# A transformer layer with full attention: the parts of q and k laid out in DRAM by part instead of by head

## The chip, the cores and the metric

The kernel runs on one core of a Trainium2 chip. The metric is the time of one execution on the device, in microseconds (us). Three runs of the kernel before gave 714.35, 713.9 and 712.18 us, a median of 713.9 us. One more execution was taken with the profiler on: it lasted 712.87 us, of which 711.1 us lie between its first and last instruction (the span).

## The reference

Two sequences of 1024 tokens with 256 features go through one layer: a layer norm whose scale and shift come from a time step, attention with 16 heads of 16 features, and a gated feed-forward part of 1024 features. The score of every pair of tokens gets a bias that is read from memory, and masked keys are dropped. In short:

```
emb = silu(_sin_emb(timestep)) @ W_ada + b_ada
scale, shift = split(emb)
x = _ln(src) * (1 + scale) + shift
q, k, v = x @ Wq + bq, x @ Wk + bk, x @ Wv + bv        # 16 heads of 16 features
scores = einsum('bhqd,bhkd->bhqk', q / sqrt(16), k) + attention_bias   # (2, 16, 1024, 1024)
scores = where(src_mask, -inf, scores)
ctx = softmax(scores) @ v
x = x + (ctx @ Wo + bo)
h = _ln(x) * g2 + beta2
ff = h @ W1 + b1;  ff = ff * sigmoid(1.702 * ff)
return x + (ff @ W2 + b2)
```

The bias alone is 2 x 16 x 1024 x 1024 numbers of four bytes, 134 MB, and each is read once.

## The kernel before, in words

The program has three stages: the projections, the attention over 32 heads (16 heads of each of two sequences; the code calls them U units, u = 0 to 31), and the feed-forward part.

**Projections.** The 2048 tokens are taken in four groups k of 512. For each group, four blocks n of 128 features are computed: two of q, two of k, a block being eight heads of 16 features. To multiply q and k with bf16 operands and yet keep more digits, each float is cut into three bf16 parts that add up to it; ScalarE writes the first two parts, and VectorE or GpSimd the third, into `qk_parts`, a tile of 128 partitions with room for 4 blocks x 3 parts x 512 tokens. There are two such tiles, one of them named `odd_parts` (the other lies in `big`), for even and odd groups. From there SyncE's queue stores the parts to DRAM (`q_parts`, `k_parts`), each part of a block with a DMA of its own: 4 groups x 4 blocks x 3 parts are 48 stores of 128 x 512 elements. The same queue stores the normalised input with its bias to `x_dram`, four times.

**Attention.** A score tile is 128 queries x 1024 keys; a head has eight (t = 0 to 7). One matrix product over 128 rows does all the products of parts at once: `q_st` holds eight slices of 16 rows, each slice one part of q (parts 0, 1, 2, 0, 1, 2, 0, 1), and `k_st` holds the parts of k that these meet (0, 1, 0, 1, 0, 1, 2, 2). `load_stacks` (line 205 on) fills them from DRAM with seven DMAs for each head: three for q of 3, 3 and 2 parts (`Q_STACK`), four for k of 2, 2, 3 and 1 parts (`K_STACK`). A part of a head is 16 rows of 1024 elements, 2 KB each. Both stacks have two places, for even and odd heads.

The bias goes through `ring`, which has eight places, one for each tile t. A place goes round like this: the bias is loaded into it (line 205, 512 KB, one DMA), GpSimd adds the mask (line 665, all tiles but t = 6), VectorE adds the scores, with the sign turned, and takes the extreme of each row (line 704), ScalarE takes the exponential (line 746), TensorE transposes it (line 806), ScalarE and VectorE copy the transpose to `big` (lines 767 and 722), and the place is free for the bias of the next head. TensorE also computes the scores two tiles ahead (line 795) and multiplies the previous head's transposes by v (line 819).

**The order on SyncE's queue.** SyncE issues nearly all loads, in a fixed order. In a head it waits for a place of the ring to come free (`pt_ready`), issues the bias load of the next head into it, and after tile 5 issues the seven loads of the stacks that the head after that one needs. The next bias loads, of tiles 6 and 7, stand behind these seven on the queue. TensorE waits for the stacks (`stacks_in`) only before the first scores of their head. In the projection stage the stores of a block are issued when its third part is ready (`part3_ready`); the loads of the first two heads' stacks and the first bias loads of head 1 stand between the stores. ScalarE, TensorE and SyncE wait for stored parts by `parts_saved`, whose targets `stored_parts` counts.

Of the kernel before, what the change touches and what calls it, by code (L numbers as in the profile page):

```python
# [28 lines left out]
B, S, D, H, F = 2, 1024, 256, 16, 1024  # L29
HD = D // H  # L30
U = B * H
T = S // P
DC = D // P
# [3 lines left out]
GN = GT * P  # L37
# [7 lines left out]
PARTS = 3  # L45
# [23 lines left out]
BF16 = mybir.dt.bfloat16  # L69
# [6 lines left out]
def layer_kernel(nc, a, out):  # L76


    q_parts = nc.dram_tensor("q_parts", (U, PARTS, HD, S), BF16, kind="Internal").ap()

    k_parts = nc.dram_tensor("k_parts", (U, PARTS, HD, S), BF16, kind="Internal").ap()
    x1_dram = nc.dram_tensor("x1_dram", (B, S, D), F32, kind="Internal").ap()

    ctx = ExitStack()
    with ctx:
# [3 lines left out]
        def sem(name):  # L89
            return ctx.enter_context(nc.semaphore(name))  # L90
# [16 lines left out]
        def as_chunks(name):  # L107
            return a[name].rearrange("(c p) n -> p c n", p=P)
# [33 lines left out]
        def carve(*shape, dt=F32):  # L142

            n = int(np.prod(shape)) // {U8: 4, BF16: 2}.get(dt, 1)
            flat = big_words[:, taken[0]:taken[0] + n]
            taken[0] += n
            assert taken[0] <= 2 * T * S
            if dt != F32:
                flat = flat.bitcast(dt)
            if len(shape) == 1:  # L150
                return flat
            names = "abc"[:len(shape)]
            sizes = dict(zip(names[1:], shape[1:]))
            return flat.rearrange(f"p ({' '.join(names)}) -> p {' '.join(names)}", **sizes)
# [14 lines left out]
        qk_parts = [carve(QK, PARTS, GN, dt=BF16), odd_parts]  # L169
# [24 lines left out]
        parts_saved = [[sem(f"parts_saved{s}_{n}") for n in range(QK)] for s in range(2)]  # L194
# [8 lines left out]
        def load_bias(sp, u, t):  # L203

            sp.dma_start(ring[:, t, :], a["bias"][u, t * P:(t + 1) * P, :]).then_inc(bias_in[t], 16)

        def load_stacks(sp, u, parity):

            for src, dst, stack in ((q_parts, q_st, Q_STACK), (k_parts, k_st, K_STACK)):
                for slot, first, end in stack:  # L210
                    rows = slice(slot * HD, (slot + end - first) * HD)
                    sp.dma_start(dst[rows, parity, :], src[u, first:end, :, :].rearrange("a d s -> (a d) s"))\
                      .then_inc(stacks_in[parity], 16)

        def stored_parts(groups):

            return 16 * PARTS * groups

        def b_qk(n):

# [41 lines left out]
        @block.sync  # L262
        def _(sp):
            for dst, src in early_loads:

                sp.dma_start(dst, src, allow_slow_non_contiguous=True).then_inc(early_in, 16)

            def load_x(b):
                sp.dma_start(x1[:, b, :, :], a["x"][b, :, :].rearrange("(t p) d -> p t d", p=P))\
                  .then_inc(x_in_ready[b], 16)  # L270

            def load_mask(b):
                sp.dma_start(mask_u8[b], a["mask"][b, :, :].rearrange("(t p) k -> p t k", p=P))\
                  .then_inc(mask_in[b], 16)

            load_x(0)
            sp.dma_start(w_ada, as_chunks("W_ada")).then_inc(w_ada_in, 16)
            for dst, src in const_loads:
                sp.dma_start(dst, src, allow_slow_non_contiguous=True).then_inc(consts_in, 16)
            load_x(1)  # L280
            load_mask(0)

            def store_x1(k):
                b, g = divmod(k, NG)
                sp.wait_ge(x1_b_o_ready, k + 1)
                sp.dma_start(x1_dram[b, g * GN:(g + 1) * GN, :].rearrange("(c p) d -> p c d", p=P),
                             x1_b_o[:, :, :]).then_inc(x1_saved, 16)

            store_x1(0)
            load_mask(1)  # L290
            for k in range(B * NG):
                b, g = divmod(k, NG)
                if k + 1 < B * NG:
                    store_x1(k + 1)
                if k == NG:

                    for s in range(2):
                        for n in range(QK):
                            sp.wait_ge(parts_saved[s][n], stored_parts(NG // 2))
                    load_stacks(sp, 0, 0)  # L300
                if k == NG + 1:
                    load_stacks(sp, 1, 1)
                for n in range(QK):

                    if k == B * NG - 1:

                        sp.wait_ge(pt_ready[1], T + n + 1)
                        load_bias(sp, 1, n)
                    sp.wait_ge(part3_ready[b], QK * g + n + 1)
                    dst = (q_parts, k_parts)[n // DC]  # L310
                    first_head = b * H + (n % DC) * (H // DC)
                    for part in range(PARTS):
                        sp.dma_start(dst[first_head:first_head + H // DC, part, :, g * GN:(g + 1) * GN],
                                     qk_parts[k % 2][:, n, part, :]).then_inc(parts_saved[k % 2][n], 16)

        @block.gpsimd
        def _(pool):
# [14 lines left out]
        def _(act):  # L332
# [37 lines left out]
            for k in range(B * NG):  # L370
                b, g = divmod(k, NG)
                for n in range(QK):
                    act.wait_ge(qk_ready, QK * k + n + 1)
                    if k >= 2:
                        act.wait_ge(parts_saved[k % 2][n], stored_parts(k // 2))
                    act.activation(qk_parts[k % 2][:, n, 0, :], banks[:, 2 + n % 2, :], ACT.Identity,
                                   bias=b_qk(n)).then_inc(part1_ready, 1)
                    if n > 0:
                        second_part(k, n - 1)
                    convert_mask(MASKS_BESIDE * k + n, MASKS_BESIDE * k + n + 1)  # L380
                if g == 0 and b + 1 < B:
                    deviation(b + 1)
                if k + 1 < B * NG:
                    copy_xT(k + 1)
                second_part(k, QK - 1)
                convert_mask(MASKS_BESIDE * k + QK, MASKS_BESIDE * (k + 1))
                for t in range(HALF, T if k == 0 else HALF):
                    load_bias(act, 0, t)
                if k == B * NG - 2:

                    act.activation(e_neg, e_neg, ACT.Exp)
# [249 lines left out]
        @block.sync  # L641
        def _(sp):
            def head(u, parity, ahead=True, first=0):
                for t in range(first, T):

                    sp.wait_ge(pt_ready[1], T + T * u - T + t + 1)
                    load_bias(sp, u, t)
                    if t == 5 and ahead:

                        sp.wait_ge(scores_ready, T * u)  # L650
                        load_stacks(sp, u + 1, 1 - parity)

            head(1, 1, first=QK)
            for s in range(2):
                for n in range(QK):
                    sp.wait_ge(parts_saved[s][n], stored_parts(NG * B // 2))
            head_pairs(sp, 2, U - 2, head)
            head(U - 2, 0)
            head(U - 1, 1, ahead=False)
# [631 lines left out]
```

## Time and profile before

| | |
|---|---|
| median of three runs | 713.9 us |
| profiled execution | 712.87 us |
| its span | 711.1 us |
| its mean granted TensorE clock | 0.997 of full speed |
| moved by DMA | 172.58 MB, 68445 packets |
| attention stage | about 70 us to 590 us of the span |

Times are counted from the start of the span. An engine's busy time is given beside its share of the span; idle time before an instruction is put down to what released it. The share of the DMA engines is a mean over the core's 16 engines: 0.50 can be all of them half the time or half of them all the time. In the table of stretches, the last three columns are TensorE's granted clock, that share, and the rate in GB/s.

### The profile page before, as it was taken

What the parts mean: (1) busy time and instruction counts of PE and PEld (TensorE: products, weight loads), DVE (VectorE), ACT (ScalarE), POOL (GpSimd) and SP (SyncE); (2) the same over time, 40 slices, a digit from 0 to 9 for tenths busy, and PEclk for the clock granted to TensorE, in tenths of its full rate; (3) what the DMA queues carried; (4) which work ended last, traced back from release to release, by engine and by line L of the source; (5) the groups of instructions that cost most, each with busy time, mean ns of one, the idle gap of its engine ahead of it and who ended that gap; (6) DMA issues with size and microseconds to landing.
All of it is one profiled execution on the core that took longest, in us unless ns stands there. A gap on an engine that the chain in (4) does not pass through costs nothing.

```text
span 711.1 us, 17423 instructions
## 1 busy us (share of the span) xinstructions
PE 670.8 (94%) x5640; PEld 469.3 (66%) x5640; DVE 548.8 (77%) x1005; ACT 576.9 (81%) x824; POOL 558.6 (79%) x290
## 2 busy tenths in 40 slices
PE   3779879999999999999999999999999998899997
PEld 1444646666666666666666666666666667789897
DVE  6985858888888888888888888888888886576431
ACT  2678768999989999999899899998999986877550
POOL 2327969999988999998999999998999945283590
PEclk9999999999999999999999999999999999999999
DMA  8886699989999989999999899999999960000001
GB/s 273 272 301 204 224 329 299 305 290 294 298 316 294 311 285 299 303 274 311 301 315 298 295 290 306 293 287 307 316 298 293 296 209 2 1 0 30 31 1 60
DMA packets 68445, 172.58 MB, mean 243 GB/s; under 512 B 9409, under 2 KB 26305, under 8 KB 68417
## 3 DMA queue, kind: packets, MB, share of 16 engines
q1 hardware_dynamic: 66304, 164.86, 71.8%
q10 hardware_dynamic: 1152, 4.19, 1.6%
q0 software_dynamic: 960, 3.15, 1.3%
q8 instruction: 17, 0.28, 0.2%
q14 instruction: 12, 0.09, 0.0%
HBM read 161.69 MB, written 10.49 MB: 242 GB/s over the span
## 4 chain that ended last, share of the span: by engine, by line
POOL 43%; PE 36%; issue 8%; DVE 5%; DMA 4%; ACT 3%; SPq 1%; POOLq 0%; DVEq 0%; ACTq 0%
POOL ring L665 41%; PE banks L806 10%; PE banks L1220 6%; PE banks L1206 5%; PE banks L795 5%; PE banks L819 5%; DMA big<-in_mask 2%; PE banks L1183 1%; DVE big L722 1%; DMA ring<-in_bias 1%; PE banks L792 1%; DMA x_dram<-x_b_o 1%; POOL x_b_o L679 1%; DVE ring L704 1%; POOL big L685 1%
## 5 line engine op out<-in xcount | busy, mean ns | idle before, releaser
L665 POOL TENSOR_TENSOR ring<-ring,neg_mask 128x1024 f32<-128x1024 f32 x224 | 472.5, 2145 | 36.4 <-DMA ring<-in_bias 36.4
L704 DVE CUSTOM_DVE_ANT_0 ring<-banks,ring 128x1024 f32<-128x1024 f32 x256 | 312.2, 1220 | 74.6 <-issue 57.4
L746 ACT ACTIVATE ring<-ring,neg_max 128x1024 f32<-128x1024 f32 x256 | 294.8, 1151 | 41.6 <-DVE neg_max L704 34.5
L806 PEld LDWEIGHTS banks<-ident,ring 128*128 128x128 f32 x2048 | 235.8, 140 | 70.1 <-DVE big L722 16.1
L806 PE MATMUL banks<-ident,ring 128*128 128x128 f32 x2048 | 268.8, 274 | 6.7 <-ACT ring L746 2.6
L767 ACT ACTIVATE big<-banks 128x512 f32<-128x512 f32 x320 | 181.9, 589 | 12.0 <-PE banks L806 12.0
L795 PE MATMUL banks<-k_st,q_st 128*128 128x512 bf16 x512 | 153.3, 381 | 3.5 <-DVE big L505 1.5
L819 PE MATMUL banks<-big,v_st 128*32 128x256 f32 x2048 | 136.4, 385 | 0.0
L722 DVE COPY big<-banks 128x512 f32<-128x512 f32 x192 | 131.0, 682 | 2.0 <-PE banks L806 2.0
L819 PEld LDWEIGHTS banks<-big,v_st 128*32 128x32 f32 x2048 | 53.8, 109 | 43.5 <-issue 21.0
L795 PEld LDWEIGHTS banks<-k_st,q_st 128*128 128x128 bf16 x512 | 42.3, 98 | 51.9 <-DVE neg_max L704 37.5
L955 POOL TENSOR_TENSOR gated_lo<-unsplit,gated_hi 128x512 fp32r<-128x512 f32 x32 | 41.1, 1296 | 42.6 <-ACT gated_hi L1025 41.5
L1123 DVE SCALAR_TENSOR_TENSOR unsplit<-banks,cols,sig 128x512 f32<-128x512 f32 x32 | 23.7, 750 | 16.3 <-ACT sig L1020 16.2
L550 PE MATMUL banks<-big 128*128 128x512 f32 x64 | 29.7, 604 | 5.7 <-DVE big L505 4.8
L1020 ACT ACTIVATE sig<-banks,cols 128x512 f32<-128x512 f32 x32 | 21.9, 689 | 13.3 <-PE banks L1206 13.2
L550 PEld LDWEIGHTS banks<-big 128*128 128x128 f32 x64 | 11.4, 190 | 21.7 <-issue 11.0
L679 POOL TENSOR_TENSOR x_b_o<-ctx_all,b_o_row 128x1024 f32<-128x1024 f32 x4 | 9.4, 2358 | 20.8 <-DMA x_dram<-x_b_o 12.6
L1134 DVE TENSOR_TENSOR v_all<-banks,v_all 128x512 f32<-128x512 f32 x8 | 5.5, 690 | 26.1 <-PE banks L1220 21.3
L1025 ACT ACTIVATE gated_hi<-unsplit 128x512 fp32r<-128x512 f32 x32 | 20.0, 625 | 3.3 <-DVE unsplit L1123 3.3
L1206 PE MATMUL banks<-hT_hi,w_hi 128*128 128x512 f32 x64 | 20.0, 394 | 1.6 <-DVE unsplit L1123 1.6
L704 DVE DVE_READ_ACCUMULATOR2_ANT neg_max<- 128x1 f32 x256 | 21.2, 83 | 0.0
L356 ACT ACTIVATE neg_mask<-big 128x1024 bf16<-128x1024 uint8 x16 | 16.6, 1051 | 4.1 <-DMA big<-in_mask 4.1
(126 smaller groups left out, 546.4 us busy)
## 6 DMA issues: line engine op xcount, KB each, us to landing
ring<-in_bias SPq DMA_DIRECT2D x248, 512.0 KB, 5.0
q_st<-q_parts SPq DMA_DIRECT2D x64, 96.0 KB, 4.3
ring<-in_bias ACTq DMA_DIRECT2D x8, 512.0 KB, 6.6
k_st<-k_parts SPq DMA_DIRECT2D x64, 64.0 KB, 4.2
k_st<-k_parts SPq DMA_DIRECT2D x32, 96.0 KB, 4.2
ctx_all<-in_x SPq DMA_DIRECT2D x2, 1024.0 KB, 8.3
big<-in_mask SPq DMA_DIRECT2D x2, 1024.0 KB, 13.0
w<-in_W POOLq DMA_DIRECT2D x2, 1024.0 KB, 7.6
```

The lines of the kernel that those rows point to most:

```text
L550: last = nc.tensor.matmul(banks[:, 2 + n % 2, :], w[:, kc, c * P:(c + 1) * P], xT[k % 2][:, kc, :], start=(kc == 0), stop=(kc == DC - 1))
L665: pool.tensor_tensor(ring[:, t, :], ring[:, t, :], neg_mask[:, bass.ds(u // H, 1), t, :].rearrange("p o k -> p (o k)"), ALU.add).then_inc( ...
L704: nc.vector.tensor_tensor_reduce(out=ring[:, t, :], in0=banks[:, s:s + 2, :].rearrange("p b n -> p (b n)"), in1=ring[:, t, :], scale=-1.0, ...
L722: nc.vector.tensor_copy(pts[parity][:, HALF:T, t * P:(t + 1) * P], banks[:, pt_bank(1, t), :].rearrange("p (k q) -> p k q", k=HALF))\
L746: act.activation(ring[:, t, :], ring[:, t, :], ACT.Exp, scale=-1.0, bias=neg_max[:, parity, t:t + 1]).then_inc(probs_ready, 1)
L767: act.activation(pts[parity][:, half * HALF:(half + 1) * HALF, t * P:(t + 1) * P], banks[:, pt_bank(half, t), :].rearrange("p (k q) -> p k ...
L795: last = nc.tensor.matmul(banks[:, s + c, :], q_st[:, parity, t * P:(t + 1) * P], k_st[:, parity, c * 512:(c + 1) * 512], start=t not in P ...
L806: last = nc.tensor.transpose(banks[:, pt_bank(half, t), k * P:(k + 1) * P], ring[:, t, kt * P:(kt + 1) * P], ident[:, :])
L819: last = nc.tensor.matmul(banks[VW * j:VW * (j + 1), 6, 0:QW], v_st[:, parity, kt, :], pts[parity][:, kt, j * QW:(j + 1) * QW], start=(kt ...
L955: pool.tensor_tensor(gated_lo[g][:, f, :], unsplit[:, f % STAGED, :], gated_hi[g][:, f, :].bitcast(F32), ALU.subtract)\
L1206: last = nc.tensor.matmul(banks[:, f % UP_BANKS, :], (w_1_hi, w_1_lo)[left][:, kc, f * P:(f + 1) * P], (hT_hi, hT_lo)[right][b][:, DC * g ...
L1220: last = nc.tensor.matmul(banks[:, UP_BANKS + i, j * D:(j + 1) * D], (gated_hi[g], gated_lo[g])[left][:, f, t * P:(t + 1) * P], (w_2_hi, w ...
```

## The change

The DRAM tensors `q_parts` and `k_parts` change from [head, part, row, key] to [part, head, row, key]. In the projection stage the three parts of a block now go out with one DMA, which has 128 rows (8 heads x 16 rows) as its outer dimension, then 3 parts, then 512 keys; 16 such stores take the place of 48, and `stored_parts` counts 16 for each group of 512 tokens in place of 48. The loads of the stacks read the same slices, seven for each head with the same sizes and destinations, but the parts of one head no longer lie next to each other in DRAM: between two parts of a head lie 32 heads.

```diff
-    q_parts = nc.dram_tensor("q_parts", (U, PARTS, HD, S), BF16, kind="Internal").ap()
+    q_parts = nc.dram_tensor("q_parts", (PARTS, U, HD, S), BF16, kind="Internal").ap()
-    k_parts = nc.dram_tensor("k_parts", (U, PARTS, HD, S), BF16, kind="Internal").ap()
+    k_parts = nc.dram_tensor("k_parts", (PARTS, U, HD, S), BF16, kind="Internal").ap()
...
-                    sp.dma_start(dst[rows, parity, :], src[u, first:end, :, :].rearrange("a d s -> (a d) s"))\
+                    sp.dma_start(dst[rows, parity, :], src[first:end, u, :, :])\
                       .then_inc(stacks_in[parity], 16)
...
-            return 16 * PARTS * groups
+            return 16 * groups
...
-                    for part in range(PARTS):
-                        sp.dma_start(dst[first_head:first_head + H // DC, part, :, g * GN:(g + 1) * GN],
-                                     qk_parts[k % 2][:, n, part, :]).then_inc(parts_saved[k % 2][n], 16)
+                    sp.dma_start(dst[:, first_head:first_head + H // DC, :, g * GN:(g + 1) * GN]
+                                 .rearrange("p h d s -> (h d) p s"),
+                                 qk_parts[k % 2][:, n, :, :]).then_inc(parts_saved[k % 2][n], 16)
```

The order of instructions changes on SyncE's queue alone. This is the piece from the projection stage, the second group of tokens and what follows it; the sizes are those of the side that is written, `big` holds the first tile of parts, and x2 or x6 counts equal instructions in a row:

```order
 L286 DMA x_dram<-x_b_o 128x4x256
-L313 DMA q_parts<-odd_parts 8x16x512 x6
-L313 DMA k_parts<-odd_parts 8x16x512 x6
+L312 DMA q_parts<-odd_parts 128x3x512 x2
+L312 DMA k_parts<-odd_parts 128x3x512 x2
 L286 DMA x_dram<-x_b_o 128x4x256
```

Twelve stores became four; the written side of a store began with a dimension of 8 (the heads) and begins with one of 128.

This is the piece inside the loop over the heads, the stacks of the head after next, on the same queue (`ISA` is register arithmetic for the address):

```order
 L205 DMA ring<-in_bias 128x1024
 L212 ISA
-L212 DMA q_st<-q_parts 48x1024 x2
-L212 DMA q_st<-q_parts 32x1024
-L212 DMA k_st<-k_parts 32x1024 x2
-L212 DMA k_st<-k_parts 48x1024
+L212 DMA q_st<-q_parts 48x1x1024 x2
+L212 DMA q_st<-q_parts 32x1x1024
+L212 DMA k_st<-k_parts 32x1x1024 x2
+L212 DMA k_st<-k_parts 48x1x1024
 L212 ISA
 L212 DMA k_st<-k_parts 16x1024
```

The seven loads stand where they stood. Their written side keeps its 48 or 32 rows. The side that is read was one block of 48 or 32 rows of 1024 and is now 3 x 16 x 1024 or 2 x 16 x 1024, by the line of the code above; the last load, of one part, is 16 x 1024 on both sides as before.

## Rows read from the trace of the kernel before

**Rows 1.** The page: busy time and share of each engine.

```profile
PE 670.8 (94%) x5640; PEld 469.3 (66%) x5640; DVE 548.8 (77%) x1005; ACT 576.9 (81%) x824; POOL 558.6 (79%) x290
```

**Rows 2.** Stretches: busy us by engine, then clock, DMA share, GB/s.

```profile
110.00:210.00 100.00, 98.76 (x928) 66.17 (x927) 86.10 (x154) 90.42 (x127) 95.69 (x46) 1.00 0.93 295
310.00:410.00 100.00, 99.70 (x941) 66.70 (x933) 85.06 (x150) 90.78 (x128) 92.32 (x44) 1.00 0.93 299
```

**Rows 3.** SyncE's queue, two heads: start us, us, what was issued.

```profile
286.13 12.18 SPq L205 DMA_DIRECT2D ring<-in_bias  x8
298.51 1.26 SPq L212 DMA_DIRECT2D q_st<-q_parts  x3
299.87 1.80 SPq L212 DMA_DIRECT2D k_st<-k_parts  x4
301.92 12.23 SPq L205 DMA_DIRECT2D ring<-in_bias  x8
...
317.75 12.19 SPq L205 DMA_DIRECT2D ring<-in_bias  x8
```

**Rows 4.** The page's DMA issues: count, KB each, median us to landing.

```profile
ring<-in_bias SPq DMA_DIRECT2D x248, 512.0 KB, 5.0
q_st<-q_parts SPq DMA_DIRECT2D x64, 96.0 KB, 4.3
k_st<-k_parts SPq DMA_DIRECT2D x64, 64.0 KB, 4.2
...
q_parts<-odd_parts SPq DMA_DIRECT2D x12, 128.0 KB
k_parts<-odd_parts SPq DMA_DIRECT2D x12, 128.0 KB
```

**Rows 5.** GpSimd's waits, whole span: us in total, times, longest us.

```profile
POOL ring L665 <- DMA ring<-in_bias: 36.4, 34, 2.2
```

**Rows 6.** SyncE's queue in the projection stage.

```profile
52.23 0.47 SPq L286 DMA_DIRECT2D x_dram<-x_b_o  x1
52.75 5.15 SPq L313 DMA_DIRECT2D q_parts<-odd_parts  x6
57.94 3.91 SPq L313 DMA_DIRECT2D k_parts<-odd_parts  x6
```

**Rows 7.** Stretches of the projection stage.

```profile
46.00:48.00 2.00, 2.00 (x14) 1.82 (x13) 0.70 (x2) 1.64 (x3) 0.25 (x1) 1.00 0.57 180
48.00:50.00 2.00, 2.00 (x10) 1.46 (x8) 1.98 (x2) 2.00 (x4) 2.00 (x1) 1.00 0.53 180
...
54.00:56.00 2.00, 1.75 (x4) 0.68 (x4) 1.96 (x6) 2.00 (x4) 0.00 (x0) 1.00 0.91 306
56.00:58.00 2.00, 1.62 (x4) 0.68 (x4) 2.00 (x5) 2.00 (x4) 0.00 (x0) 1.00 0.54 176
58.00:60.00 2.00, 2.00 (x14) 1.63 (x13) 1.44 (x3) 1.80 (x4) 1.78 (x1) 1.00 0.54 185
```

**Rows 8.** Stretches within a head: stack loads moving, then bias loads alone.

```profile
302.00:303.20 1.20, 1.15 (x15) 0.25 (x8) 1.06 (x3) 1.09 (x2) 1.20 (x1) 1.00 0.95 222
305.00:307.00 2.00, 2.00 (x26) 1.13 (x24) 2.00 (x5) 1.43 (x3) 2.00 (x2) 1.00 0.99 385
```

**Rows 9.** GpSimd's waits between 30 and 108 us.

```profile
POOL x_b_o L679 <- DMA x_dram<-x_b_o: 12.6, 2, 8.1
...
POOL ring L665 <- DMA ring<-in_bias: 8.1, 6, 2.0
```

**Rows 10.** Stretches around the one slow stretch of TensorE's clock.

```profile
600.00:605.00 5.00, 2.65 (x25) 2.44 (x24) 3.84 (x8) 3.33 (x7) 0.00 (x0) 1.00 0.00 0
605.00:608.40 3.40, 3.40 (x19) 3.40 (x18) 2.18 (x8) 3.40 (x7) 0.00 (x0) 0.50 0.00 0
```

## The prediction

> **What bounds the kernel now.** I read the shares of the engines first, then the attention stage by stretches, then SyncE's queue, because the change touches only DMAs. TensorE is the busiest engine [rows 1], and in the attention stage it is busy 99 to 100 us of 100, with GpSimd at 92 to 96 [rows 2]: these two pace the heads. A head takes 15.8 us (317.75 - 301.92, and 301.92 - 286.13 gives the same [rows 3]). The DMA engines are the third to look at: their mean share there is 0.93 at 295 to 299 GB/s [rows 2]. They are not the bound, but not far from it: GpSimd waits 34 times for a bias load, 36.4 us in all [rows 5], about once a head.
>
> The bytes agree. A head loads 8 x 512 KB of bias [rows 4] and the stacks' 16 parts (8 of q, 8 of k) of 32 KB, 512 KB. Spread evenly, each of 16 DMA engines carries 64 rows of 4 KB (262 kB) and 16 rows of 2 KB (33 kB), 295 kB in 15.8 us or 18.7 GB/s; 16 times that is 299 GB/s, as measured. So the reader is to see two things: the stage has no room for more work on a DMA engine than about 7 parts in 100, and it has this little room on each engine, not on their mean.
>
> **Which engines a copy uses.** The trace has a kind of DMA whose outer dimension is small: the 48 stores of parts, whose written side is 8 x 16 x 512. While little but these is moving, the DMA share stands at 0.53 to 0.57 with 176 to 185 GB/s [rows 7]; the store to `x_dram`, with 128 outer rows, was issued at 52.23 [rows 6] and while it moves the share goes to 0.91. The stores were issued at twelve in 9 us [rows 6] and were always in arrears, so 0.54 is not 16 engines half idle; it is eight engines full. And since two stores in arrears still fill only eight, they are the same eight each time. The page also gives no landing time for exactly these stores, and gives one for the loads [rows 4], as if fewer than 16 completions came. I read from this that a DMA is dealt out by its outer dimensions: 8 against 128 gives eight engines, 48 against 48 gives sixteen.
>
> The loads of the stacks become 48 rows written against 3 x 16 rows read, and 32 against 2 x 16. By the same dealing they run on three and on two engines, always the same ones, in shares of 16 rows. The Trainium skill, "DMA: Bandwidth & Descriptors", section "Why a DMA increments its semaphore by 16 and not by 1", states this as a rule: the number of engines is the largest number up to 16 that divides the slowest dimension of both sides, and on this kind of queue they are the lowest-numbered ones. By that rule, the trace agrees: 8 and 128 give 8, and 0.54 of 16 is 8.6.
>
> **The change part by part.**
>
> Stores, 48 to 16. They now have 128 outer rows on both sides and so use all engines, and SyncE issues 16 in place of 48; the old ones cost 3.91 us for six [rows 6], 0.65 us each. What it can give is in the waits of this stage: GpSimd waits 12.6 us for the `x_dram` stores, which share the engines with the parts, and 8.1 us for the first bias loads of head 1, issued between the stores [rows 9]. Only a part is behind the stores; bounds are 0 and 20.7 us, and I take 8 us, about the second of the two rows.
>
> Issue of the loads: seven as before, about 3.1 us a head (1.26 + 1.80 [rows 3]). Cost 0.
>
> Loads of the stacks, the term that decides. Count the rows on the first engine, for one head: six loads of two or three parts put 16 rows on it each, the last load (16 rows against 16) puts one, 97 rows of 2 KB or 199 kB, where there were 33 kB. The second engine gets the same, the third 3 x 16 + 1 = 49 rows, the thirteen others one row each (97 + 97 + 49 + 13 = 256, all of them). The bias adds its 262 kB on every engine. The first two engines then carry 461 kB for each head.
>
> Price of these bytes. An engine's best rate: with bias loads alone in motion 385 GB/s at share 0.99 is 24.3 GB/s for a busy engine [rows 8]. Its mean rate in the stage: 299 / (16 x 0.93) = 20.1 GB/s [rows 2]. For rows of 2 KB: while the stack loads move it is 222 / (16 x 0.95) = 14.6 GB/s [rows 8]; the stores, also on few engines, make 185 / (16 x 0.54) = 21.4 GB/s with rows of 1 KB [rows 7]. The bias part is 262 / 24.3 = 10.8 us at least and 262 / 20.1 = 13.0 us at most; an engine that always has work queued is nearest to the first row, so 10.8. The stack part is between 199 / 24.3 = 8.2 us and 199 / 14.6 = 13.6 us. Neither the stores (alone on few engines) nor the present loads (all engines into few partitions at once) are quite the case; halfway between their rates, 18.0 GB/s, it is 11.0 us. Sum: 21.8 us of work on the first engine for each head, with ends at 19.0 and 26.6.
>
> Does it lie beside other work? All of it lies beside the 15.8 us of the compute engines, and what is over shows: 21.8 - 15.8 = 6.0 us a head. A bias tile is complete only when its share on the first engine has landed, and the loads of tiles 6 and 7 stand behind the seven stack loads on the queue [rows 3]. The ring's eight places are one head of work, so a burst of 11 us alone could be ridden out; but the sum is over 15.8 us in every head, the reserve is used up in two or three heads, and from then on the first engine is never idle and sets the pace. Behind a late bias tile wait GpSimd, then VectorE, ScalarE and TensorE, in this order, and SyncE, which gets its ring places later. The stacks themselves come in time: they are issued a head before they are used and stand ahead of the bias tiles that everybody waits for.
>
> Thirty bursts (for heads 2 to 31) lie in the loop: 30 x 6.0 = 180 us. Those of heads 0 and 1 lie in the projection stage; head 0's stacks now need some 11 us to land in place of 4.3 [rows 4] while TensorE waits for them, which costs up to 7 us and eats most of the 8 us of the stores. I put the two at 0 to -3 us together. TensorE will stand idle several microseconds in each head. After 5 us in which it was busy only 2.65 it ran 3.4 us at half its clock, 1.2 in place of 2.4 GHz [rows 10]. That would cost up to 1.7 us a head; I count 0, since it falls beside the surplus of the first DMA engine, and 1.7 x 30 = 51 us if that cover is gone.
>
> Sum against the profiled execution: 712.9 + 180 - 3 = 890 us; the runs' median of 713.9 stands 1 us above that execution, less than I can resolve.
>
> **Rivals.**
>
> A: the loads stay on all engines, because the 48 rows of the written side alone decide. Then only the stores count: 712.9 - 8 = 705 us, faster. For it: the written side is unchanged. Against it: in the stores the SBUF side has 128 partitions and the DRAM side 8 heads, and they ran on eight; there the small side won. It decides as soon as the first engine's work stays under 15.8 us. The Trainium skill, same page, section "Rules for kernel authors", advises coalescing many small transfers into one large; by that rule alone this is the case that comes.
>
> B: three and two engines, but other ones for each load. The load evens out over a head, no engine goes over 15.8 us, and only a burst in one place is left; between 705 and 716 us, I say 710. Against it: the stores in arrears kept to eight.
>
> C: dealing allows only some numbers, and three becomes one. Then the first engine has 48 rows of each of three loads, 16 of each of three and one: 193 rows, 395 kB, 22.0 us at 18.0 GB/s; with 10.8 us that is 32.8 us a head, 712.9 + 30 x 17.0 = 1223 us. For it: the trace shows only 8 and 16.
>
> **How the numbers follow.** Forecast 0.85, A 0.08, B 0.03, C 0.04. The forecast's own ends are 712.9 + 30 x (19.0 - 15.8) = 809 and 712.9 + 30 x (26.6 - 15.8) = 1037 us. The upper end needs both high prices at once; the lower one needs every row at the best rate, which the thirteen less loaded engines make possible. I let the range run from 800 to 985 us; A and B lie below it, C above, with a little of the forecast on top. A difference under 0.3% can't be told from none here. Faster: A and most of B, 0.10; same 0.01; slower 0.89.
>
> **What would show it.** After: a head of 20 to 23 us on SyncE's queue; DMA share down from 0.93 to about 0.6 with 200 to 240 GB/s; TensorE at 70 to 80 us busy of 100, with stretches at half clock; GpSimd's waits for bias loads at 100 us or more; stack loads landing in 8 us or more; in the projection stage shares near 1.0 while parts are stored, and landing times for the new stores but none for stack loads of two or three parts. I am wrong on the step of the engines if the head stays at 15.8 us; wrong on the price if shares fall but the head is outside 19.0 to 26.6.

## The result and the profile after

The changed kernel takes 874.7 us (median of four runs, 868.7 to 875.6) against 713.5 us, a ratio of 1.2237 with a 95% interval of 1.221 to 1.2263. The forecast was 890 us, in a range of 800 to 985. The profiled execution spans 872.9 us.

The page of the changed kernel, its engines and the DMA issues (columns as in rows 1 and 4):

```profile
PE 702.3 (80%) x5576; PEld 477.0 (55%) x5640; DVE 553.2 (63%) x1005; ACT 581.1 (67%) x824; POOL 557.4 (64%) x290
...
ring<-in_bias SPq DMA_DIRECT2D x248, 512.0 KB, 11.8
q_st<-q_parts SPq DMA_DIRECT2D x64, 96.0 KB
...
k_st<-k_parts SPq DMA_DIRECT2D x64, 64.0 KB
```

Every engine does the work it did, over a longer span. A bias load lands 11.8 us after its issue in place of 5.0 [rows 4], and the stack loads have lost their landing time, as the old stores had none.

The attention stage by stretches, in the changed kernel; the last four rows lie in one head, three while SyncE issues stack loads and one while it issues bias loads:

```profile
110.00:210.00 100.00, 79.00 (x695) 50.79 (x705) 66.54 (x117) 70.06 (x98) 72.72 (x35) 0.97 0.70 219
310.00:410.00 100.00, 78.15 (x689) 50.04 (x696) 62.98 (x110) 67.03 (x94) 66.92 (x32) 0.97 0.72 226
...
407.00:409.00 2.00, 1.09 (x8) 0.86 (x8) 0.62 (x1) 1.31 (x3) 2.00 (x2) 1.00 0.25 90
409.00:411.00 2.00, 0.68 (x3) 0.20 (x4) 1.15 (x3) 1.35 (x2) 2.00 (x2) 1.00 0.17 68
411.00:413.00 2.00, 2.00 (x24) 1.25 (x26) 1.73 (x4) 1.55 (x3) 2.00 (x2) 1.00 0.14 53
417.00:419.00 2.00, 2.00 (x25) 1.17 (x24) 1.74 (x4) 1.53 (x3) 2.00 (x2) 1.00 1.03 298
```

TensorE is busy 78 to 79 us of 100 where it was busy 99 to 100 [rows 2]. The DMA share is down to 0.70: the queue was not short of work, most engines were. Within a head the reader sees it at once. For six microseconds the share is 0.25, 0.17, 0.14; of 16 engines that is 4.0, 2.7 and 2.2, where three and two were forecast. Then the next bias loads are issued, and all engines are busy. A mean of 0.70 hides both. What these few engines still move is not the stack loads alone: of the 124 packets of data from 407 to 413 us, 82 are rows of 4 KB, bias loads issued before the burst that have not landed yet, and 42 are rows of 2 KB. The first engines are that far behind the others, and they never catch up: in no stretch of 1 us between 110 and 550 us are fewer than 2.05 engines busy.

SyncE's queue in the changed kernel, two heads, and the waits of GpSimd and VectorE for bias loads (us in total, times, longest):

```profile
404.22 2.41 SPq L212 DMA_DIRECT2D q_st<-q_parts  x3
406.74 6.23 SPq L212 DMA_DIRECT2D k_st<-k_parts  x4
413.22 12.27 SPq L205 DMA_DIRECT2D ring<-in_bias  x8
...
434.56 12.22 SPq L205 DMA_DIRECT2D ring<-in_bias  x8
...
455.95 12.83 SPq L205 DMA_DIRECT2D ring<-in_bias  x8
```

```profile
POOL ring L665 <- DMA ring<-in_bias: 200.7, 32, 10.2
...
DVE ring L704 <- DMA ring<-in_bias: 103.2, 30, 7.1
```

A head takes 21.3 to 21.4 us here. GpSimd waits about once a head, as before, but 6.3 us each time in place of 1.1 [rows 5]; VectorE waits for the one tile that GpSimd does not mask, 3.4 us each time. And there is something that I had not forecast: issuing the seven stack loads holds SyncE for 2.41 + 6.23 = 8.6 us in place of 3.1 [rows 3]. The eight bias loads between two bursts take 12.3 us as before. So 12.3 + 8.6 and small gaps also make a head of 21.3. That is a rival explanation, and the experiments had to part the two. Not all of the 8.6 us is a backlog. In the projection stage, where no bias load is queued ahead, the same seven loads take 2.37 + 2.52 = 4.9 us to issue; only the other 3.7 us come with the full engines:

```profile
61.12 2.37 SPq L212 DMA_DIRECT2D q_st<-q_parts  x3
63.54 2.52 SPq L212 DMA_DIRECT2D k_st<-k_parts  x4
```

The projection stage of the changed kernel while parts are stored, beside rows 7:

```profile
54.00:56.00 2.00, 2.00 (x5) 0.68 (x4) 1.96 (x6) 1.92 (x4) 0.00 (x0) 1.00 1.02 347
```

A stretch in which only part stores are moving now fills all engines at 347 GB/s (the `x_dram` store issued before them landed at 53.7 us). Before, such stretches had 0.54 and 180.

### The profile page after: what moved, and what is told of

Read it like the earlier page. It is cut to its first block and busy times, and to the rows that moved or that the text cites. A ratio compares the mean times of both kernels' runs of the same rounds, so it can differ in the third digit from the quotient of the medians.

```text
span 872.9 us, 17327 instructions
## 1 busy us (share of the span) xinstructions
PE 702.3 (80%) x5576; PEld 477.0 (55%) x5640; DVE 553.2 (63%) x1005; ACT 581.1 (67%) x824; POOL 557.4 (64%) x290
## 5 line engine op out<-in xcount | busy, mean ns | idle before, releaser
L806 PE MATMUL banks<-ident,ring 128*128 128x128 f32 x2048 | 283.2, 283 | 55.3 <-ACT ring L746 35.1
L806 PEld LDWEIGHTS banks<-ident,ring 128*128 128x128 f32 x2048 | 242.1, 145 | 136.3 <-DVE big L722 58.7
L795 PE MATMUL banks<-k_st,q_st 128*128 128x512 bf16 x479 | 149.9, 390 | 81.6 <-DVE neg_max L704 72.7
L819 PE MATMUL banks<-big,v_st 128*32 128x256 f32 x2048 | 144.1, 402 | 0.0
L795 PEld LDWEIGHTS banks<-k_st,q_st 128*128 128x128 bf16 x512 | 40.3, 98 | 137.0 <-DVE neg_max L704 100.1
L819 PEld LDWEIGHTS banks<-big,v_st 128*32 128x32 f32 x2048 | 56.0, 112 | 47.4 <-issue 26.8
L550 PE MATMUL banks<-big 128*128 128x512 f32 x64 | 31.5, 637 | 4.8 <-DVE big L505 4.0
L550 PEld LDWEIGHTS banks<-big 128*128 128x128 f32 x64 | 12.1, 200 | 21.4 <-issue 11.8
L1134 DVE TENSOR_TENSOR v_all<-banks,v_all 128x512 f32<-128x512 f32 x8 | 5.5, 690 | 26.1 <-PE banks L1220 21.3
L1206 PE MATMUL banks<-hT_lo,w_hi 128*128 128x512 f32 x64 | 19.8, 390 | 0.0
## 6 DMA issues: line engine op xcount, KB each, us to landing
ring<-in_bias SPq DMA_DIRECT2D x248, 512.0 KB, 11.8
```

Of the source, the lines that this page charges most:

```text
L550: last = nc.tensor.matmul(banks[:, 2 + n % 2, :], w[:, kc, c * P:(c + 1) * P], xT[k % 2][:, kc, :], start=(kc == 0), stop=(kc == DC - 1))
L795: last = nc.tensor.matmul(banks[:, s + c, :], q_st[:, parity, t * P:(t + 1) * P], k_st[:, parity, c * 512:(c + 1) * 512], start=t not in P ...
L806: last = nc.tensor.transpose(banks[:, pt_bank(half, t), k * P:(k + 1) * P], ring[:, t, kt * P:(kt + 1) * P], ident[:, :])
L819: last = nc.tensor.matmul(banks[VW * j:VW * (j + 1), 6, 0:QW], v_st[:, parity, kt, :], pts[parity][:, kt, j * QW:(j + 1) * QW], start=(kt ...
L1206: last = nc.tensor.matmul(banks[:, f % UP_BANKS, :], (w_1_hi, w_1_lo)[left][:, kc, f * P:(f + 1) * P], (hT_hi, hT_lo)[right][b][:, DC * g ...
```

## The experiments

The theories in the expectations: E, the first DMA engine has more work for each head than the compute engines; Q, SyncE is held by the stack loads and the bias loads behind them go out late; L, the parts lie far apart in DRAM and are slow to read. Each kernel was timed against the kernel before on the same chip. "Head" below is the mean time of a head, from the issue of the first bias load of head 2 to that of head 31, over 29 heads: before (557.3 - 97.8) / 29 = 15.85 us, changed (712.8 - 97.1) / 29 = 21.23 us.

| kernel | median us | ratio to before, 95% | head us |
|---|---|---|---|
| changed kernel | 874.7 | 1.2237 (1.221 to 1.2263) | 21.23 |
| loads dealt by rows | 708.9 | 0.9928 (0.9911 to 0.9945) | 15.86 |
| all loads by part | 730.1 | 1.0214 (1.019 to 1.0239) | 16.44 |
| 48 stores | 867.3 | 1.2145 (1.2123 to 1.2167) | 21.02 |
| loads apart | 897.4 | 1.2599 (1.2554 to 1.2643) | 22.03 |
| before, parts padded by a row | 875.6 | 1.2226 (1.2173 to 1.2278) | 20.99 |
| stack loads on ScalarE's queue | 909.2 | 1.2725 (1.2688 to 1.2761) | 22.50 |
| q by part | 742.6 | 1.0391 (1.0344 to 1.0437) | 16.76 |
| k mostly by part | 778.0 | 1.0888 (1.0828 to 1.0947) | 18.16 |
| by rows, 48 stores | 709.8 | 0.9954 (0.9935 to 0.9972) | 15.82 |
| by rows, loads apart | 708.3 | 0.9938 (0.9917 to 0.9959) | 15.86 |

**Loads dealt by rows, the rest of the change kept.**

```diff
+GROUPED = ((0, 3, 0), (3, 3, 1), (6, 2, 2))
...
-            for src, dst, stack in ((q_parts, q_st, Q_STACK), (k_parts, k_st, K_STACK)):
...
+            for slot, n, k_part in GROUPED:
+                rows = slice(slot * HD, (slot + n) * HD)
+                sp.dma_start(q_st[rows, parity, :], q_parts[0:n, u, :, :].rearrange("p d s -> d p s"))\
...
+                             k_parts[k_part:k_part + 1, u, :, :].rearrange("p d s -> d p s")
+                             .broadcast_to([HD, n, S]))\
```

> The changed kernel, with its DRAM layout and its 16 stores, but the stack loads read 16 rows outermost and the parts inside (16 x 3 x 1024 in place of 3 x 16 x 1024), so the rows of a slice are dealt over all 16 engines; q and k are paired as k part 0 with q parts 0 to 2, k part 1 with q parts 0 to 2, k part 2 with q parts 0 and 1, which are the same eight products, in six loads for each head. Theory E (the first DMA engine has more work per head than the compute engines): that work falls from 461 to 295 kB, a head takes 15.8 us again, and what is left is the gain of the stores, 700 to 710 us. Theory Q (SyncE is held while it issues the stack loads, 8.6 us in place of 3.1, and the bias loads behind them are late on every engine): the same, as nothing fills up. Theory L (parts lie far apart in DRAM, and that makes the reads slow): 850 us or more, since the layout is unchanged.

Measured: 708.9 us, head 15.86. The side that is read is 16 x 3 x 1024 in place of 3 x 16 x 1024, from the same DRAM tensor, and the whole loss is gone. This excludes L. It is also faster than the kernel before, by 0.7%. Its page has landing times again for all stack loads and for the new stores:

```profile
q_st<-q_parts SPq DMA_DIRECT2D x64, 96.0 KB, 4.2
...
q_parts<-odd_parts SPq DMA_DIRECT2D x4, 384.0 KB, 5.4
```

**The kernel before, with one unused row behind each part.**

```diff
-    q_parts = nc.dram_tensor("q_parts", (U, PARTS, HD, S), BF16, kind="Internal").ap()
+    q_parts = nc.dram_tensor("q_parts", (U, PARTS, HD + 1, S), BF16, kind="Internal").ap()
...
-                    sp.dma_start(dst[rows, parity, :], src[u, first:end, :, :].rearrange("a d s -> (a d) s"))\
+                    sp.dma_start(dst[rows, parity, :], src[u, first:end, 0:HD, :])\
```

(`k_parts` and the stores follow.)

> The kernel before, with its 48 stores over eight engines, and with its DRAM order [head, part, row, key], but with one unused row after the 16 of every part. Parts of a head still lie side by side (34 KB apart), but a load can no longer be read as one block of 48 rows: it is 3 x 16 or 2 x 16, as in the changed kernel. Theory E (the outer dimension of 3 or 2 sends the load to three or two engines): a head takes 21.2 us as in the changed kernel, 713.9 + 30 x 5.4 = 876 us, plus or minus 12. Theory L (the parts lie 1 MB apart and are slow to read): no change, 714 us.

Measured: 875.6 us, head 20.99. This is the change's whole loss without the change: old order, old 48 stores, parts side by side. Only the outer dimension of the read went from 48 or 32 rows to 3 or 2 parts. With the experiment above this settles that the loss comes from the outer dimension of the read side and not from the new order in DRAM. By which way it costs the time, E or Q, the next experiments and the landing times have to say.

**The changed kernel with 48 stores.** The three parts of a block go out one by one again, each 128 x 512.

```diff
+                    for part in range(PARTS):
+                        sp.dma_start(dst[part, first_head:first_head + H // DC, :, g * GN:(g + 1) * GN]
+                                     .rearrange("h d s -> (h d) s"),
+                                     qk_parts[k % 2][:, n, part, :]).then_inc(parts_saved[k % 2][n], 16)
```

> The changed kernel with one store for each part again, 48 in place of 16, each of 128 x 512 over all engines; loads as changed. Theory E and theory Q: the loads decide, 865 to 885 us, within 1% of the changed kernel (874.7 us). If the number of stores were what made the kernel slower or held it back, this differs from it by more than 1%.

Measured: 867.3 us. The number of stores is no part of the loss. That it comes out 0.8% below the changed kernel, with intervals that do not touch, is not explained; most of the difference is in the heads (21.02 against 21.23), after the stores are long done.

**Stack loads apart.** One behind each of seven bias loads, in place of a burst.

```diff
                     load_bias(sp, u, t)
-                    if t == 5 and ahead:
...
-                        load_stacks(sp, u + 1, 1 - parity)
+                    if t < 4 and late:
+                        load_stacks(sp, u, parity, [t])
+                    if t >= 5 and ahead:
...
+                        load_stacks(sp, u + 1, 1 - parity, [t - 1])
```

> The changed kernel with its seven stack loads on three and two engines, but not in one burst: one stands behind each of the bias loads of tiles 5, 6, 7 and of tiles 0 to 3 of the next head. The bytes on every engine are unchanged. Theory E: the first engine still has 461 kB a head, at the 21.6 GB/s of the changed kernel 21.3 us, so 860 to 885 us. Theory Q: no burst fills the queue, SyncE issues each load in 0.4 us and a head takes 16 to 17 us, 720 to 755 us.

Measured: 897.4 us, head 22.03. SyncE's queue in this kernel:

```profile
404.13 0.34 SPq L205 DMA_DIRECT2D ring<-in_bias  x1
404.66 0.34 SPq L214 DMA_DIRECT2D k_st<-k_parts  x1
406.55 0.34 SPq L205 DMA_DIRECT2D ring<-in_bias  x1
407.18 0.78 SPq L214 DMA_DIRECT2D q_st<-q_parts  x1
```

No stack load takes more than 0.8 us to issue now, and yet the head is not shorter but longer. Q expected 720 to 755 us. But E's own range, 860 to 885 us, was missed too: the same bytes cost 0.8 us a head more. GpSimd now waits 130 times instead of 32, and TensorE has a wait that the changed kernel does not have at all, 4.4 us in every head, for the last of the stack loads:

```profile
POOL ring L669 <- DMA ring<-in_bias: 211.6, 130, 5.7
...
PE banks L799 <- DMA k_st<-k_parts: 133.2, 30, 8.8
```

The edit did more than spread the loads. It also put the last of them behind tile 3 of the next head, and behind the backlog of the first engines it lands some 9 us after its issue (412.35 to 421.24), when TensorE already wants it. While TensorE waits, no ring place comes free, SyncE has nothing to issue, and even the first engines run dry for a moment:

```profile
424.00:425.00 1.00, 1.00 (x5) 0.53 (x4) 0.69 (x1) 0.95 (x1) 1.00 (x2) 0.50 0.05 18
```

A share of 0.05 is 0.8 of one engine. In the changed kernel there is no such stretch; here 18 of 440 have fewer than 1.7 engines busy. The extra 0.8 us has a likely cause in this; that it is the whole of it is not shown. And since the kernel is held by a new wait, it is weaker evidence against Q than its time suggests.

**Stack loads on ScalarE's queue.**

```diff
-                    if t == 5 and ahead:
-
-                        sp.wait_ge(scores_ready, T * u)
-                        load_stacks(sp, u + 1, 1 - parity)
...
+                    if t == T - 1 and stacks:
+                        act.wait_ge(scores_ready, T * u + T)
+                        load_stacks(act, u + 2, parity)
```

> The changed kernel, but the seven stack loads of heads 2 to 31 are issued on ScalarE's queue, at about the same time as before; SyncE's queue in the loop holds bias loads alone. The bytes on every DMA engine are the same. Theory E: the first engine still has 461 kB a head, at least 21.2 us, so 865 to 905 us (the upper part if packets of both queues take turns, as when the loads were spread). Theory Q (bias loads are late because SyncE is held behind the stack loads): SyncE is free, 715 to 760 us.

Measured: 909.2 us, head 22.50, just above E's range and far from Q's. ScalarE is now the one that is held:

```profile
403.31 2.33 ACTq L212 DMA_DIRECT2D q_st<-q_parts  x3
405.74 2.71 ACTq L212 DMA_DIRECT2D k_st<-k_parts  x4
408.50 0.60 ACT L766 ACTIVATE big<-banks 128x512 f32<-128x512 f32 x1 [4.26 <-issue]
```

ScalarE stands behind its own DMA issues for 4.26 us here, and in all 142.6 us in 30 times. Most of that is the plain price of these loads: a burst takes 5.6 us on the mean, against 4.9 us with no bias loads queued ahead. The chain of the attention stage runs through ScalarE's issues for 23% of the time, so they account for this kernel's being slower than the changed one at least in part. SyncE is free and the time does not fall, against Q; but a new hold took the place of the old one, and by itself this kernel does not part E from Q. The kernels below do.

**Less on the first engine, in two steps.** With q loaded part by part the first engine has 57 rows of 2 KB for each head, with most of k part by part 70, in the changed kernel 97.

```diff
+                    step = 1 if src is q_parts else end - first
...
+                    step = end - first if src is q_parts or slot == 0 else 1
```

(The first line is q by part, the second k mostly by part; each load then takes `step` parts.)

> The changed kernel, with q's stack loaded part by part (eight loads of 16 rows, over 16 engines) and k's four loads as changed. The first engine has 8 + 49 = 57 rows of 2 KB, 117 kB, with the bias 379 kB. The changed kernel moves 461 kB in 21.2 us, 21.7 GB/s. Theory E, if the time goes with the bytes on the fullest engine: 17.5 us a head, 713.9 - 5 + 30 x 1.6 = 757 us, between 740 and 775. If any load on few engines costs a head the same, it would be above 820; if only the number of rows per load counts and not the sum, above 820 too.

> The changed kernel, with q's three loads and the first of k's as changed, and the other six parts of k loaded one by one over 16 engines. The first engine has 48 + 16 + 6 = 70 rows of 2 KB, 143 kB, with the bias 405 kB. Theory E, at 21.7 GB/s: 18.7 us a head, 713.9 - 5 + 30 x 2.85 = 794 us, between 775 and 815, and above the kernel with 57 rows by 30 to 45 us.

Measured: 742.6 and 778.0 us, heads 16.76 and 18.16, both in their ranges and 35 us apart. The first bias load behind each burst in the kernel with 70 rows (these heads, 17.2 and 17.5 us, are shorter than its mean), and GpSimd's waits in it:

```profile
400.43 10.75 SPq L205 DMA_DIRECT2D ring<-in_bias  x8
...
417.65 10.98 SPq L205 DMA_DIRECT2D ring<-in_bias  x8
...
435.13 10.15 SPq L205 DMA_DIRECT2D ring<-in_bias  x7
```

```profile
POOL ring L667 <- DMA ring<-in_bias: 105.5, 32, 5.0
```

From 70 to 97 rows it is 55.3 kB more and 21.23 - 18.16 = 3.07 us more: 18.0 GB/s. From 57 to 70 rows, 26.6 kB and 1.40 us: 19 GB/s. Carried back from the changed kernel at 18.0 GB/s, 199 kB of stack rows are 11.0 us and leave 10.2 us for the bias. The 57-row point stands less firmly, as the next experiment shows, and because its first engines have idle moments (8 of 440 stretches of 1 us with fewer than 1.7 engines busy).

**All loads by part.** Sixteen loads of 16 rows for each head, all on 16 engines.

```diff
+                    for part in range(first, end):
+                        at = (slot + part - first) * HD
+                        sp.dma_start(dst[at:at + HD, parity, :], src[part, u, :, :])\
```

> The changed kernel, but each stack load of two or three parts is issued as that many loads of one part, 16 rows against 16 rows: 16 loads for each head in place of 7, all on 16 engines. Theory E: 295 kB on each engine, 15.8 us a head, 700 to 725 us, a little lost where bias tiles 6 and 7 stand behind 16 issues of 0.37 us. Theory Q (the time that SyncE needs for the stack loads adds to the head one for one, 12.3 us + issue): 16 x 0.37 = 5.9 us makes 18.5 us a head, 713 + 30 x 2.7 = 795 us.

Measured: 730.1 us, head 16.44, outside both ranges (700 to 725 and 795). The DMA share is 0.80 to 0.81 in the attention stage, and no engine has more than 295 kB a head. The queue in this kernel, and GpSimd's waits:

```profile
404.08 3.67 SPq L213 DMA_DIRECT2D q_st<-q_parts  x8
407.85 3.62 SPq L213 DMA_DIRECT2D k_st<-k_parts  x8
...
POOL ring L666 <- DMA ring<-in_bias: 52.5, 41, 3.6
```

The issues take 7.3 us, 4.2 more than before, and cost 0.6 us a head: not one for one, as Q had it, but not nothing, as E had it. This is the run that excludes Q as the cause of the long heads: SyncE is held nearly as long as in the changed kernel (7.3 against 8.6 us), 12.3 + 7.3 would be 19.6 us, and the head takes 16.44. Behind the hold the eight bias loads go out in 8.0 and 8.8 us in place of 12.3. The kernel with q by part issues for 6.4 us, so up to about 0.6 us of its 0.9 us over 15.85 can be issue time. The kernel with 70 rows issues for 5.9 us, less than these two, and yet takes 18.16; there the engine decides.

**By rows, with 48 stores, and by rows, loads apart.** The first is the store loop shown above on the kernel dealt by rows; the second:

```diff
+                    if t == 1 and late:
+                        load_stacks(sp, u, parity, [2])
+                    if t in (5, 7) and ahead:
...
+                        load_stacks(sp, u + 1, 1 - parity, [(t - 5) // 2])
```

> The kernel with loads dealt by rows (e1_rows, 708.9 us, ratio 0.9928), but with 48 stores of one part, each over all 16 engines. If its gain comes from the stores using 16 engines in place of eight: again about 709 us. If it comes from SyncE issuing 16 stores in place of 48, which lets the first bias loads of head 1 out earlier: 712 to 714 us, no gain over the kernel before.

> The kernel with loads dealt by rows, with its six stack loads in three pairs behind the bias loads of tiles 5 and 7 and of tile 1 of the next head, in place of one burst behind tile 5. On 16 engines no engine is full, so spreading should neither cost what it cost on three engines (2.6%) nor gain much: TensorE is busy 99.7 us of 100. 706 to 711 us. If spreading as such is what cost 22 us there (more issues between bias loads), it costs here too: above 715 us.

Measured: 709.8 and 708.3 us. The intervals of the two kernels with 16 and with 48 stores overlap (0.9911 to 0.9945, 0.9935 to 0.9972), so whether the gain comes from fewer stores or from stores on all engines is not settled; most of it is there with 48. Loads apart cost nothing on 16 engines, so issuing them between bias loads costs nothing as such. It is not quite the same order as in the kernel with loads apart on three: the last pair goes out behind tile 1 and not tile 3, and TensorE hardly waits for stacks here (1.9 and 1.4 us in all).

## Why the prediction was right, and where it was not

**Which engines a copy uses: right.** Six microseconds at shares of 0.25 to 0.14 show the two or three engines, the padded kernel shows that the outer dimension alone does it, and the kernel dealt by rows that it is undone by the order of two dimensions. By the rule of the Trainium skill ("DMA: Bandwidth & Descriptors", section "Why a DMA increments its semaphore by 16 and not by 1") the largest common divisor up to 16 of 16 and 48 is 16, of 3 and 48 is 3: both runs agree. I had also read the missing landing times as a mark of such loads. The profile leaves them out for the one-part load of k too, which shares its semaphore with the others, so the mark seems to belong to the group and not to the single load.

**The sum for a head: right, and term by term: 21.8 forecast and 21.23 measured.** The landing times of the bias loads show both terms, because a tile is complete only when the slowest engine has done its share. From the tile 6 behind a burst to the tile 5 before the next, the eight bias tiles of the changed kernel land in a row, one each 1.32 us; then none lands for 12.0 us. In one head they land at 426.1, 427.4, 428.6, 430.1, 431.3, 432.5, 433.8 and 435.3 us, and the next at 447.5; GpSimd starts again right behind the second of a row, the tile 7 it has waited for, and masks seven tiles without a pause:

```profile
406.07 14.72 POOL L665 TENSOR_TENSOR ring<-ring,neg_mask 128x1024 f32<-128x1024 f32 x7 [6.69 <-DMA ring<-in_bias]
427.41 14.72 POOL L665 TENSOR_TENSOR ring<-ring,neg_mask 128x1024 f32<-128x1024 f32 x7 [6.62 <-DMA ring<-in_bias]
```

Over 27 heads the mean is 8 x 1.32 = 10.5 us of bias, 25 GB/s on the slowest engine, and 12.0 - 1.3 = 10.7 us of stack rows, 18.6 GB/s; the terms forecast were 10.8 and 11.0. The straight line through the kernels with 70 and 97 rows gives 10.2 and 11.0, and the one with 57 rows lies on it (10.2 + 117 / 18.0 = 16.7, measured 16.76) with the reserves named above. That the first engine is never idle fits as well: two engines are busy in every stretch, though the trace does not say which two. The 18.0 GB/s was a choice halfway between two rows, 14.6 and 21.4, of which neither was the case; that it came out so near is luck in part.

One reading that the prediction starts from does not hold: that a share of 0.93 leaves a DMA engine room for about 7 parts in 100 more. At these prices the kernel before has 10.5 + 33 / 18.6 = 12.3 us of work on each engine in a head of 15.85 us, by estimate, so the room was over a fifth. The sum did not use that reading.

**Issue of the loads at cost 0: wrong.** They hold SyncE 8.6 us, not 3.1: 4.9 us because a load on three or two engines takes longer to issue even where no bias load is queued ahead, and 3.7 us because these engines are behind. In the changed kernel it made no difference that a run shows: the first engines have work at all times, so a bias load issued earlier would only have waited there. But the cost was there, and the step as put was false. Where the engines have room, as in the kernel with loads by part, issue time does cost something (0.6 us a head), and where the issuer does other work, as ScalarE does, it is paid.

**Stores, 8 us: mis-sized.** The kernel dealt by rows gains 5.0 us (0.72%). Of my two rows only the second gave: GpSimd's wait for the `x_dram` stores stayed at 12.9 us, and its wait for bias loads up to 108 us fell from 8.1 us [rows 9] to 3.6:

```profile
POOL x_b_o L683 <- DMA x_dram<-x_b_o: 12.9, 2, 8.9
...
POOL ring L669 <- DMA ring<-in_bias: 3.6, 4, 2.4
```

**TensorE's clock beside other work: right.** In the changed kernel the granted clock is 0.97 in the attention stage; in the padded one it is 0.91 to 0.93, with a head no longer than there:

```profile
110.00:210.00 100.00, 78.87 (x658) 48.94 (x650) 61.19 (x107) 65.00 (x91) 64.88 (x32) 0.93 0.72 229
310.00:410.00 100.00, 86.09 (x717) 54.56 (x717) 66.71 (x118) 72.06 (x100) 72.94 (x35) 0.91 0.74 225
```

So stretches at 1.2 GHz were not what set the time, and the 51 us were not paid.

**The count of heads and the end.** 29 heads at 5.38 us are 156 us of the 161.2 between the medians; the rest lies behind the first bias load of head 31 (160.1 us are left from there in place of 153.8). Up to the first bias load of head 2 the changed kernel is 0.65 us ahead, within the 0 to 3 us that the prediction gave to the stores and head 0's stacks together. I had forecast 30 x 6.0 - 3 = 177 us. The excess of a head was put at 6.0 us and is 5.4: over 30 heads that is 18 us too much, about the 15 us by which 890 is over. The share of the DMA engines was put at about 0.6 and is 0.70 to 0.72: the shares of the bias stretches are near 1.0 at 298 GB/s, where I had counted with 385.

**Rivals.** A (all engines) is out by the shares; its time, 705 us, is nearly what the kernel dealt by rows reaches at 708.9. B (other engines for each load) is out, since the load did not even out. C (one engine) is out, at 1223 us.

**Open.** How much of the 0.8 us a head that loads apart cost on three engines is TensorE's wait for the last stack load, and how much of the ScalarE kernel's loss is its held issues; no run takes either away alone. Why a head is 0.2 us shorter with 48 stores. Why the rate of the first engines is lower for rows of 2 KB than of 4 KB; no run changes the length of a row.

## What to carry to other kernels

Before a DRAM layout is changed, look at the access on both sides of every copy that touches it, not only of the one that is to get better: the outermost dimension of either side decides over how many engines the copy is dealt, and a merge of "two dimensions that happen to be contiguous" can be what held it at 16. A mean share of the DMA engines well under 1 does not say that there is room; divide the work by engine, or look at it in stretches of 2 us. The repair was to put the 16 rows outermost and the 3 parts inside, which left the gain of the stores and none of the loss.

## What the runs showed that I had not expected

- Seven stack loads on few engines take 4.9 us to issue with no bias loads queued ahead, against 3.1 us for the same bytes on 16 engines [rows 3], and 8.6 us when those engines are behind: the issuing engine waits for full ones as well.
- In the kernel with loads by part, 16 issues of 0.46 us in place of 7 (7.3 us against 3.1) cost 0.6 us a head, with a DMA share of 0.81 and the same bytes on every engine. The two bias loads that stand behind them are the likely way; no run tests it.
- Landing times show the slowest engine where shares do not. With the first two engines behind, the shares go from 0.14 to over 1.0 within a head, while the bias tiles land evenly, one each 1.32 us, and then none for 12.0 us.
- A share near 1.0 does not say what an engine can move: at 1.03 the rate was 298 GB/s in the changed kernel, against 385 GB/s at 0.99 in the kernel before [rows 8].
